# A two-layer graph attention on 8 cores: an earlier third gather, three gathers in halves, other places for the layer-1 groups, a prepared output and a moved branch

## The chip, the cores and the metric

One Trainium2 chip, 8 cores that run the same program on their own rows, with no exchange between them. The time of a run is the device time of the slowest core. TensorE is PE in the profile, VectorE is DVE, ScalarE is ACT, GpSimd is POOL, SyncE is SP.

## The reference

4096 nodes with 128 features, a sparse 0/1 adjacency (about two ones in a row), two layers with a residual around each.

```python
# layer 0
h = maximum(layernorm(x), 0)
e = (tanh(h @ W + b) @ a)[:, 0]
att = softmax of e over the neighbours of each row (mask adj > 0 and valid)
x = x + att @ (h @ W)
# layer 1
h = maximum(layernorm(x), 0)
u = (h @ W1.T + b1) @ w + bw ;  v = (h @ W2.T) @ w
att = softmax over neighbours of (u[:, None] + v[None, :])
prop = att @ h where the row has a neighbour, else h
x = x + 0.5 * prop + 0.5 * h
```

## The kernel before, in words

Each core owns 512 nodes (4 tiles of 128, `OT`). It needs layer 1 for its own nodes, and so layer 0 for them and for all their neighbours elsewhere. There are at most 7 x 128 such neighbours (`ST` = 7 slot tiles).

**Layer 0, first part (0 to 58 us).** For all 32 tiles of nodes: layer norm, projection, tanh, score, exponential. The weighted values are kept in `gmat0` as an f16 pair hi and lo, 129 + 129 columns a tile (128 features and the weight). Meanwhile the own adjacency columns are loaded (`load_own`), the own rows are summed in PSUM (`sum_own`, 16 matmuls a batch), and a list of the needed neighbours is made (`list_slots`).

**Layer 0, second part (the gathers).** For each slot tile s, POOL issues `gather(s)` (128 rows of the adjacency, 16 KB each, written as bf16) and `gather_slot(s)` (node row and own adjacency column). At s >= 2 it first waits for the landing of tile s - 2 (`AHEAD`). Only tile 6 comes in two halves with a semaphore each. POOL also computes the powers for the norms (`norm_rows(g)`), in the same queue. A landed tile is four chunks. For chunk k, PE turns 8 blocks (`turn_slots(k)`, line 1285), ACT copies them out of PSUM (`copy_chunk(k)`, line 589, 1.0 us), and PE sums them against `gmat0` (`sum_slots(k)`, line 1304). PE's order is turn(k + 2), sum(k), so the sums of a tile's last two chunks stand behind the landing of the next tile.

**Layer 1.** Tiles go in five groups: own tiles (0), slots 0 and 1 (1), slots 2 and 3 (2), slots 4 and 5 (3), slot 6 (4, `LAST`). For each, DVE collects the sums (`collect_slots`, line 848), adds rows, takes moments; POOL takes the root; ACT or DVE norms; `dots`, an exponential on ACT (`make_exp`), `weigh1`, then hi and lo values in `gmat1` (`make_hi1`, `make_lo1`), and the own adjacency columns scaled by a power of two (`scale_slots`, line 933). PE's `layer1(group)` (line 1322) adds hi and lo products into the own banks. `LAYER1_AFTER` says after how many chunks each of groups 0 to 2 comes; 3 and 4 follow after the last chunk. `finish` makes the output and SP stores it in two halves (line 372).

**General path.** A branch on a flag, `is_general`, stands at each engine's end: a register load and a compare-and-branch over a long fallback program that these inputs never need. On SP the flag is loaded early and the branch stands behind the stores.

## Time and profile before

| | us |
|---|---|
| median of 3 runs | 129.83 |
| lowest, highest | 129.42, 132.41 |
| the profiled execution: its time | 130.62 |
| its span, slowest core (5) | 128.9 |
| spans of the 8 cores | 122.5 to 128.9 |
| PE, DVE, ACT, POOL busy on core 5 | 97.0, 73.4, 57.3, 48.5 |

The span goes from the first to the last instruction of a core. The time of that execution is 1.7 us longer than the span of its slowest core. Busy time here is no bound: the last part of the span has little PE work.

### The profile page before, as it was taken

The numbers are of one execution on the slowest core, as the hardware profiler recorded it, in microseconds if no ns is written. First come the engines' busy times: TensorE is split into PE (matmuls) and PEld (weight loads), VectorE is DVE, ScalarE is ACT, GpSimd is POOL, SyncE is SP. The second block draws the span as 40 slices with busy tenths as digits, with TensorE's granted clock in tenths as the row PEclk, the third lists the DMA queues.
The fourth block names the chain that finished last, engine by engine and source line by source line (L and its number), as shares of the span: only waits on it lengthen the run. The fifth ranks groups of instructions, "written<-read, shape, count | busy, mean of one in ns | idle before, by whom it ended". The sixth has DMA issues, their size and how long they took to land.

```text
span 128.9 us, 2490 instructions; the slowest of 8 cores (122.5 to 128.9 us)
## 1 busy us (share of the span) xinstructions
PE 97.0 (75%) x886; PEld 81.4 (63%) x886; DVE 73.4 (57%) x314; ACT 57.3 (44%) x92; POOL 48.5 (38%) x74
## 2 busy tenths in 40 slices
PE   4988579999894897497595039998599999889200
PEld 4956467788583775376484037886489999778100
DVE  0578958799957652519922000658276161998870
ACT  4015157446445050108385305589944996720000
POOL 6998996964630182002274022070452000101000
PEclk9999999999999999959999955899779999999955
DMA  3889999999950039999509999999999950000011
GB/s 102 167 226 231 92 83 85 85 89 90 79 46 5 0 51 160 127 216 155 155 8 155 159 192 173 194 167 170 194 178 199 216 147 0 0 8 0 3 48 51
DMA packets 4866, 14.51 MB, mean 113 GB/s; under 512 B 560, under 2 KB 1328, under 8 KB 4080
## 3 DMA queue, kind: packets, MB, share of 16 engines
q0 software_dynamic: 2864, 11.73, 61.2%
q1 hardware_dynamic: 1984, 2.56, 7.8%
q8 instruction: 9, 0.15, 0.5%
q14 instruction: 9, 0.07, 0.2%
HBM read 27.66 MB, written 0.26 MB: 217 GB/s over the span
## 4 chain that ended last, share of the span: by engine, by line
DMA 37%; PE 21%; DVE 14%; POOL 12%; issue 8%; another core or an unknown queue 2%; ACT 2%; POOLq 0%; DVEq 0%; ACTq 0%
DMA arena<-in_adj,offsets 21%; DMA arena<-in_adj_own_t 17%; PE acc L1304 8%; PE acc L1285 4%; PE acc L1203 4%; POOL rstd L405 3%; PE acc L1322 3%; POOL h_sb L411 2%; POOL arena L400 2%; DVE stats L680 2%; POOL rstd L417 1%; DVE x L863 1%; ACT arena L545 1%; DVE sums L841 1%
## 5 line engine op out<-in xcount | busy, mean ns | idle before, releaser
L589 ACT ACTIVATE arena<-acc 128x1024 bf16<-128x1024 bf16 x28 | 28.3, 1020 | 21.6 <-PE acc L1285 20.0
L1304 PE MATMUL acc<-arena 128*128 128x258 f16 x224 | 32.2, 290 | 0.0
L1285 PE MATMUL acc<-ident_b,arena 128*128 128x128 bf16 x224 | 18.8, 233 | 10.9 <-DMA arena<-in_adj,offsets 10.0
L1285 PEld LDWEIGHTS acc<-ident_b,arena 128*128 128x128 bf16 x224 | 15.9, 105 | 13.5 <-DMA arena<-in_adj,offsets 10.9
L1304 PEld LDWEIGHTS acc<-arena 128*128 128x128 bf16 x224 | 22.2, 104 | 3.4
L1203 PE MATMUL acc<-arena 128*128 128x258 f16 x128 | 16.4, 283 | 2.7 <-ACT arena L545 2.7
L1203 PEld LDWEIGHTS acc<-arena 128*128 128x128 fp8e4 x128 | 12.7, 101 | 7.7 <-ACT arena L545 3.0
L417 POOL TENSOR_TENSOR rstd<-veps,minus_half 128x2 f32<-128x2 f32 (+2 forms) x5 | 3.8, 761 | 30.4 <-DVE veps L685 30.4
L848 DVE TENSOR_REDUCE sums<-acc 128x129 f32<-128x258 f32 x7 | 3.0, 427 | 20.0 <-PE acc L1304 20.0
L422 POOL DMA_INDIRECT arena<-in_adj,offsets x6 | 6.0, 994 | 14.8 <-DVE offsets L790 7.0
L1211 PE MATMUL acc<-ident 128*128 128x128 f32 x59 | 9.3, 326 | 1.9 <-POOL ones L439 1.9
L1211 PEld LDWEIGHTS acc<-ident 128*128 128x128 f32 x59 | 8.7, 173 | 2.4 <-POOL ones L439 1.9
L698 DVE TENSOR_SCALAR h_sb<-rows,meanvar,rstd 128x128 f32<-128x128 f32 x24 | 8.9, 424 | 1.9 <-POOL rstd L405 1.9
L524 ACT ACTIVATE hT<-acc 128x512 f32<-128x512 f32 x8 | 4.8, 597 | 10.9 <-PE acc L1165 10.8
L680 DVE BATCH_NORM_STATS2 stats<-rows 128x6 f32<-128x128 f32 x32 | 6.9, 277 | 2.9 <-DMA rows<-in_x 2.8
L405 POOL TENSOR_TENSOR rstd<-veps,minus_half 128x4 f32<-128x4 f32 x8 | 8.3, 1041 | 0.4 <-DVE veps L685 0.3
L1174 PE MATMUL acc<-hT,weights 128*128 128x512 f32 x16 | 8.4, 605 | 0.0
L1193 PEld LDWEIGHTS acc<-weights,thT 128*128 128x128 f32 x64 | 7.8, 192 | 0.8 <-DVE slots L784 0.8
L1193 PE MATMUL acc<-weights,thT 128*128 128x2 f32 x64 | 7.7, 242 | 0.6 <-DVE slots L784 0.6
L444 POOL TENSOR_TENSOR arena<-fg,arena 128x516 f16<-128x516 f32 x5 | 5.8, 1164 | 5.8 <-ACT arena L545 5.8
L1322 PE MATMUL acc<-gmat,arena 128*128 128x129 f16 x88 | 5.9, 220 | 2.7 <-DVE gmat L939 2.7
L541 ACT ACTIVATE wgt<-acc 128x4 f32<-128x4 f32 x8 | 1.4, 173 | 14.7 <-PE acc L1193 11.7
(152 smaller groups left out, 145.6 us busy)
## 6 DMA issues: line engine op xcount, KB each, us to landing
rows<-in_x SPq DMA_DIRECT2D x8, 256.0 KB, 7.6
arena<-in_adj_own_t POOLq DMA_DIRECT2D x8, 256.0 KB, 15.3
out<-sums SPq DMA_DIRECT2D x2, 128.0 KB, 2.8
weights<-in_params SPq DMA_DIRECT2D x1, 129.5 KB, 12.3
arena<-in_adj,offsets POOLq DMA_INDIRECT x8, 13.9
arena<-in_slot_rows,offsets POOLq DMA_INDIRECT x7, 14.6
weights<-in_params SPq DMA_DIRECT2D x1, 65.0 KB, 2.7
```

Source lines behind the costliest of these rows:

```text
L405: pool.tensor_tensor(rstd[0][:, cols], veps[0][:, cols], minus_half[:], ALU.pow).then_inc(rstd_ready, 1)
L422: pool.indirect_dma_start(gath[:, s, :], None, adj, node).then_inc(gath_landed[s], 16)
L589: act.activation(turned_sb[:, k % NCHUNK, :], pTurn[k % 2], ACT.Copy).then_inc(copied, 1)
L680: mark(dve.bn_stats(stats[:, r % GT, :], source[:, r, :]))
L698: dve.tensor_scalar(h_sb[:, b % 2, t, :], rows[:, r, :], meanvar[0][:, r, 0:1], rstd[0][:, r:r + 1], ALU.subtract, ALU.mult).then_inc(h_re ...
L1174: pe.matmul(pZ, w0_sb, hT[b % 2][:], start=True, stop=True).then_inc(z_done, 1)
L1193: mm = pe.matmul(pE[:, t, :], thT[:, t * P:(t + 1) * P], a1, start=True, stop=True)
L1203: mm = pe.matmul(acc[:, OWN_BANK + t, 0:2 * E1], mask_own[:, jb, t * P:(t + 1) * P], gmat0[:, jb, :], start=(jb == 0), stop=(jb == JB - 1))
L1211: pe.transpose(acc[:, bank, 0:P], ident[:], ident[:])
L1285: mm = pe.transpose(pTurn[k % 2][:, n * P:(n + 1) * P], gath[:, s, jb * P:(jb + 1) * P], ident_b[:])
L1304: mm = pe.matmul(acc[:, SLOT_BANK + s % 2, 0:2 * E1], turned_sb[:, k % NCHUNK, n * P:(n + 1) * P], gmat0[:, jb, :], start=(jb == 0), stop= ...
L1322: mm = pe.matmul(acc[:, OWN_BANK + m, 0:E1], scaled1[:, t, m * P:(m + 1) * P], gmat1[:, t, part * E1:(part + 1) * E1], start=(t == 0 and p ...
```

## The change

1. POOL issues the gather of tile 2 before it does the two norm steps, so right at the landing of tile 0. Tiles 4, 5 and 6 are gathered in halves, each half with its own semaphore, and the next issue waits for both.
2. `LAYER1_AFTER`: group 0 after chunk 13 (was 16), group 1 after 18 (was 22), group 2 after 25 (was 26). ACT's and DVE's steps for these groups move with them. `layer1` does all hi products of a group and then all lo products, and waits for lo only between the two.
3. A column of ones in `gmat0` counts each own row's neighbours (own matmuls are 259 columns instead of 258); `own_base` makes the part of the output that needs no attention sum, and `twice_rho` its coefficient. `finish` has one operation a tile instead of two. POOL masks the columns of slot 6 ahead; DVE's last scaling is then bf16 to bf16.
4. DVE's `is_general` branch stands ahead of the last two groups. They are there twice in the code, on both sides of the branch, and the side that runs is the `Else`.

```diff
-LAYER1_AFTER = {16: (0,), 22: (1,), 26: (2,)}
+LAYER1_AFTER = {13: (0,), 18: (1,), 25: (2,)}
...
+            pool.memset(gmat0[:, :, 2 * E1:2 * E1 + 1], 1.0).then_inc(degree_ones, 1)
...
             for s in range(ST):
                 if s >= AHEAD:
-                    pool.wait_ge(gath_landed[s - AHEAD], 16)
-                if s < ST - 1:
+                    all_landed(s - AHEAD)
+                if s < IN_HALVES:
                     gather(s)
                 else:
                     pool.wait_ge(idx_ready, 3)
                     gather_halves(s)
                 gather_slot(s)
-                if s == 1:
+                if s == 2:
                     pool.wait_ge(nrm_ready, 2)
...
                     norm_rows(0)
                 if s == 4:
                     norm_rows(1)
-            for group in range(2, LAST + 1):
+            norm_rows(2)
+            pool.wait_ge(slot_landed[ST - 1], 16)
+            pool.tensor_scalar(scaled1[:, T1 - 1, :], slot_raw[:, ST - 1, D:], slots[:, ST - 1:ST], None,
+                               ALU.mult).then_inc(last_masked, 1)
+            for group in range(3, LAST + 1):
                 norm_rows(group)
...
+                mark(dve.tensor_scalar(hcoef[:], acc[:, OWN_BANK:OWN_BANK + OT, 2 * E1], 0.5, 0.5, ALU.is_le, ALU.mult))
...
+            def scale_last():
+                dve.wait_ge(last_masked, 1)
+                dve.wait_ge(pow21_ready, LAST + 1)
+                dve.tensor_scalar(scaled1[:, T1 - 1, :], scaled1[:, T1 - 1, :], pow2[:, T1 - 1:T1], None,
+                                  ALU.mult).then_inc(scaled1_ready, 1)
...
+            def own_base():
+                link(dve.tensor_scalar(hcoef[:], hcoef[:], 0.5, None, ALU.add))
+                for t in range(OT):
+                    dve.scalar_tensor_tensor(out=base[:, t, :], in0=h2[:, t, :], scalar=hcoef[:, t:t + 1],
+                                             in1=x1[:, t, :], op0=ALU.mult, op1=ALU.add).then_inc(base_ready, 1)
...
             def finish():
-                mark(dve.tensor_tensor(uprod[:], x1[:, 0:OT, :], h2[:, 0:OT, :], ALU.add))
...
+                link(dve.scalar_tensor_tensor(out=rden[:], in0=acc[:, OWN_BANK:OWN_BANK + OT, D], scalar=TINY,
+                                              in1=rho2[:], op0=ALU.max, op1=ALU.mult))
                 link(dve.reciprocal(rden[:], rden[:]))
...
+                for t in range(OT):
+                    dve.scalar_tensor_tensor(out=sums[:, t, 0:D], in0=acc[:, OWN_BANK + t, 0:D],
+                                             scalar=rden[:, t:t + 1], in1=base[:, t, :], op0=ALU.mult,
+                                             op1=ALU.add).then_inc(out_ready, 1)
...
             general_on = is_general(dve)
+            steps_before = step[0]
             with dve.If(general_on > 0):
+                last_groups()
                 quick_done(dve)
...
+            with dve.Else():
+                step[0] = steps_before
+                last_groups()
...
             def layer1(group):
...
-                pe.wait_ge(lo1_ready, group + 1)
...
-                for t in GROUPS[group]:
-                    for m in range(OT):
-                        for part in range(2):
+                for part in range(2):
+                    if part == 1:
+                        pe.wait_ge(lo1_ready, group + 1)
+                    for t in GROUPS[group]:
+                        for m in range(OT):
```

POOL's queue from the second gather to the issue of the third, before; L422 is `gather`, L432 `gather_slot`, L503 and L417 the roots:

```order
L422 DMA arena<-in_adj,offsets 128x4096
L432 DMA arena<-in_slot_rows,offsets 128x640
L503 TENSOR_TENSOR nrm<-nrm,half 128x2 [waits nrm_ready]
L417 TENSOR_TENSOR rstd<-veps,minus_half 128x4 [waits var1_ready]
L422 DMA arena<-in_adj,offsets 128x4096 [waits gath_landed0]
```

The same place in the change (L430, L440, L517 and L425 are the same steps):

```order
L430 DMA arena<-in_adj,offsets 128x4096 [waits gath_landed0]
L440 DMA arena<-in_slot_rows,offsets 128x640
L517 TENSOR_TENSOR nrm<-nrm,half 128x2 [waits nrm_ready]
L425 TENSOR_TENSOR rstd<-veps,minus_half 128x4 [waits var1_ready]
L430 DMA arena<-in_adj,offsets 128x4096 [waits gath_landed1]
```

The third gather now waits only for the landing of tile 0; the roots follow it.

DVE around the collection of tile 5, before (L848 collects, L933 scales the slots, L939 makes lo, here of group 2):

```order
L933 TENSOR_SCALAR arena<-arena,pow,slots 128x512
L848 TENSOR_REDUCE sums<-acc 128x129 [waits chunk_summed]
L859 TENSOR_SCALAR rden<-sums,wexp 128x2 [waits slot_landed5,slot_landed4,slot_collected]
L860 RECIPROCAL rden<-rden 128x2 [waits dve_step]
L863 SCALAR_TENSOR_TENSOR x<-sums,rden,arena 128x128 [waits dve_step]
```

And in the change (L868 collects, L953 scales, L969 makes lo of group 2):

```order
L953 TENSOR_SCALAR arena<-arena,pow,slots 128x512
L969 TENSOR_TENSOR gmat<-fg,gmat 128x2x129 [waits hi1_ready]
L356 TENSOR_LOAD general [waits general_ready]
L356 ISA x2
L1169 COMPARE_AND_BRANCH
L868 TENSOR_REDUCE sums<-acc 128x129 [waits chunk_summed]
```

The lo of group 2 has moved ahead of the collection, and the flag's load and the branch stand between them.

POOL behind the last gather, in the change (L523 is the mask of slot 6, L425 the roots of groups 2, 3 and 4):

```order
L440 DMA arena<-in_slot_rows,offsets 128x640
L425 TENSOR_TENSOR rstd<-veps,minus_half 128x2 [waits var1_ready]
L523 TENSOR_SCALAR arena<-arena,slots 128x512 [waits slot_landed6]
L425 TENSOR_TENSOR rstd<-veps,minus_half 128x2 [waits var1_ready]
L425 TENSOR_TENSOR rstd<-veps,minus_half 128x1 [waits var1_ready]
```

Before, the three roots stood there alone.

## Rows read from the trace of the kernel before

**Rows 1.** The cores: span and mean granted TensorE clock.

```profile
core 5: 128.9 us, clock 0.922
```

**Rows 2.** Timeline of POOL, core 5: start, duration, line, [idle before <-releaser].

```profile
44.70 1.09 POOL L422 DMA_INDIRECT arena<-in_adj,offsets  x1 [7.05 <-DVE offsets L790]
...
63.63 1.01 POOL L417 TENSOR_TENSOR rstd<-veps,minus_half 128x4 f32<-128x4 f32 x1 [3.60 <-DVE veps L685]
64.83 1.01 POOL L422 DMA_INDIRECT arena<-in_adj,offsets  x1 [0.18 <-issue]
...
93.01 0.95 POOL L426 DMA_INDIRECT arena<-in_adj,offsets  x1 [0.27 <-issue]
```

**Rows 3.** Line 422, core 5, window of the gather issued at 44.70.

```profile
DMA to landing us min/median/max: 11.4/11.4/11.4
```

**Rows 4.** Line 426, core 5: both halves of tile 6.

```profile
DMA to landing us min/median/max: 11.6/12.5/13.3
```

**Rows 5.** Stretches of core 5: length, busy of each engine, PEclk, DMA share, GB/s.

```profile
63.60:67.20 3.60, 3.45 (x42) 2.99 (x43) 1.31 (x7) 2.14 (x4) 2.98 (x3) 1.00 0.01 4
67.20:91.50 24.30, 15.76 (x153) 13.19 (x150) 8.53 (x49) 14.06 (x20) 6.50 (x7) 0.86 0.98 172
```

**Rows 6.** Timeline of PE, core 5: first turns of tiles 1 and 2.

```profile
63.60 0.62 PE L1285 MATMUL acc<-ident_b,arena 128*128 128x128 bf16 x8 [1.42 <-DMA arena<-in_adj,offsets]
...
76.11 1.03 PE L1285 MATMUL acc<-ident_b,arena 128*128 128x128 bf16 x8 [6.67 <-DMA arena<-in_adj,offsets]
```

**Rows 7.** Timeline of PE, core 0: first turn of tile 1.

```profile
65.06 0.62 PE L1285 MATMUL acc<-ident_b,arena 128*128 128x128 bf16 x8 [3.60 <-DMA arena<-in_adj,offsets]
```

**Rows 8.** The chain that ended last, core 5, 106 to 110 us.

```profile
105.97 0.93 PE acc L1322 x16
106.90 0.45 PE acc L1285 x8
107.35 0.89 PE acc L1304 x8
```

**Rows 9.** Timeline of core 5 from the collection of tile 5.

```profile
109.62 0.43 DVE L848 TENSOR_REDUCE sums<-acc 128x129 f32<-128x258 f32 x1 [2.96 <-PE acc L1304]
...
116.03 0.42 DVE L848 TENSOR_REDUCE sums<-acc 128x129 f32<-128x258 f32 x1
...
120.03 0.54 DVE L933 TENSOR_SCALAR arena<-arena,pow,slots 128x512 bf16<-128x512 int32 x1
...
120.92 0.62 PE L1322 MATMUL acc<-gmat,arena 128*128 128x129 f16 x8 [1.60 <-DVE gmat L939]
...
122.33 0.61 DVE L970 SCALAR_TENSOR_TENSOR sums<-acc,rden,uprod 128x128 f32<-128x128 f32 x2
```

**Rows 10.** Lines 348, 1132, 93 and 372, core 5: DVE's branch, the exits, the stores.

```profile
L348 DVEq TENSOR_LOAD <-general x1: 712/712/712, 124.2 to 124.2; - x1
...
L1132 DVEq COMPARE_BRANCH  x1: 72/72/72, 125.2 to 125.2; - x1
...
L93 PEldq DRAIN  x1: 37/37/37, 125.3 to 125.3; - x1
L93 DVEq DRAIN  x1: 17/17/17, 128.2 to 128.2; - x1
L93 SPq COMPARE_BRANCH  x1: 38/38/38, 128.5 to 128.5; - x1
...
DMA to landing us min/median/max: 1.8/2.8/3.7
```

**Rows 11.** Line 93, core 0: the exits of SP and DVE.

```profile
L93 SPq COMPARE_BRANCH  x1: 38/38/38, 124.0 to 124.0; - x1
...
L93 DVEq DRAIN  x1: 40/40/40, 125.7 to 125.7; - x1
```

**Rows 12.** Groups by line and form, core 5: busy us, mean ns.

```profile
L444 POOL TENSOR_TENSOR arena<-fg,arena 128x516 f16<-128x516 f32 x5 | 5.8, 1164 | 5.8 <-ACT arena L545 5.8
...
L770 DVE TENSOR_SCALAR h<-h,acc 128x896 bf16<-128x896 f16 x1 | 0.5, 458 | 0.4 <-PE acc L1243 0.4
```

More of the change, by code:

```diff
@@ L232, in gat2_kernel @@
         gath_landed = [sem(f"gath_landed{n}") for n in range(ST)]
-        last_landed = sem("last_landed")
+        rest_landed = [sem(f"rest_landed{n}") for n in range(IN_HALVES, ST)]
         slot_landed = [sem(f"slot_landed{n}") for n in range(ST)]
@@ L604, in _ @@
                 make_h2(0, (t,))
-            copy_chunks(range(7, 10))
+            copy_chunks(range(7, 9))
             make_exp(0)
-            copy_chunks(range(10, 12))
+            copy_chunk(9)
             make_hi1(0)
+            copy_chunk(10)
+            scale_own1(0)
+            scale_own1(1)
+            copy_chunk(11)
+            scale_own1(2)
+            scale_own1(3)
             copy_chunk(12)
@@ L1006, in _, with last_groups @@
                     spread_ww()
+            def last_groups():
+                collect_slots(5)
+                add_rows(3)
+                centre_last(3)
+                norm_last(3)
+                weigh1(3)
+                scale_slots(3)
+                make_lo1(3)
+                collect_slots(6)
+                add_rows(LAST)
+                centre_last(LAST)
+                norm_last(LAST)
+                weigh1(LAST)
+                copy_hi1(LAST)
+                scale_last()
+                make_lo1(LAST)
+                finish()
             look_at_weights()
```

115 lines of the change are left out of this document (52 added, 63 removed).

## The prediction, made before the changed kernel ran

> **What bounds the kernel now.** I read the cores first, then the engines' waits, then the timeline around the longest of them. The slowest core is core 5, 128.9 us [rows 1]. From 44.7 us on the kernel lives on the gathers. POOL issues tile 0 at 44.70 and it lands 11.4 us later, at 56.1 [rows 2, 3]. At that moment tile 2 could be issued, but POOL has the roots ahead of it in its queue and comes to it at 64.83, right behind the root of group 0 at 63.63 [rows 2]. Tile 1 lands at 63.6 [rows 6], and the DMA engines then stand still: share 0.01 from 63.6 to 67.2 [rows 5]. PE pays for it with 6.67 us of waiting until tile 2 lands at 76.1 [rows 6], and then runs at the lower clock for a while: the mean granted clock of 67.2 to 91.5 is 0.86 [rows 5]. From tile 2 on the queue is never empty (share 0.98 [rows 5]). The last half lands at 93.01 + 13.3 = 106.3 [rows 2, 4], so four tiles took 30.2 us, 7.55 us each.
>
> PE is not far behind as a bound. A chunk costs a turn of 0.45 and a sum of 0.89 [rows 8], so a tile costs 5.4 us, and groups 0, 1 and 2 another 1.9, 0.9 and 0.9 (16 matmuls in 0.93 [rows 8]; group 0 has four tiles and so 32). Whole tiles, waits and the low clock have left PE with a backlog: the collection of tile 6 comes at 116.03 [rows 9], 9.7 us behind the last landing.
>
> Then comes a serial tail of 12.9 us, from 116.03 to the end. It has two parts: DVE, ACT, POOL and PE in turn until SP issues the second store at 124.8, and the way out [rows 10]. On the way out DVE branches over the fallback at 125.2 and is through at 128.2, 2.9 us later; SP is through at 128.5, since the second store, issued at 124.8, landed after 3.7 us and the first after 1.8 [rows 10]. On core 0 SP was through at 124.0 and DVE at 125.7 [rows 11]: there DVE's branch alone sets the end, 1.7 us behind the output.
>
> **Part 1, the gathers.** Tile 2 is issued at 56.1 instead of 64.83, while tile 1 is under way, and the gap goes. Two issues with their slot rows take 2.5 us of POOL ahead of the roots, so the roots can start at 58.6; that of group 0 is only wanted at 63.6, at no cost. Then five tiles follow tile 1 back to back. At 7.55 us a tile core 5 would have its last landing at 63.6 + 37.8 = 101.4. With all eight cores streaming at once I take 7.7; the first pair on core 5, 56.1 to 63.6, took 7.5, and the far end is that the memory gives no more in all than before, so that nothing lands earlier than 106.3. The core that decides is then one whose tile 1 lands latest, like core 0 at 65.1 [rows 7]: 65.1 + 38.5 = **103.6**. The gain on core 5 is larger than on the others, and the maximum over cores only gets what the second slowest leaves. Halves cost POOL one more issue of 1.2 us (0.95 and 0.27 [rows 2]) on tiles 4 and 5 (hidden, each waits for a landing anyway) and let PE start 3 us before a tile is complete.
>
> What is late next is PE. From the landing of tile 2, at 65.1 + 7.7 = 72.8, it has 20 turns, 22 sums and groups 0 to 2: 9.0 + 19.6 + 3.7 = 32.3 us, done by 105.1 if never idle at the full clock. Bound to the landings it is done 5.4 us after the last (below), at 109.0. So it has 3.9 us of slack, which absorbs a stretch of up to 7.8 us at half the clock.
>
> One wait is added here. The root of group 2 stands behind the issue of tile 6's three gathers (3.6 us) on POOL, and ACT now wants it right after chunk 18, about 2 us after tile 4 has landed. ACT then stands still for some 2.5 us with copy 19 behind it, and PE with turn 21. PE would be waiting for tile 5's halves for most of that. Between 0 and 1.1 us; I take 0.3.
>
> **Part 2, from the last landing to the collection of tile 6.** Call the last landing 0; the first half lands 2.9 us earlier (1.2 between the issues and 1.7 between the times to landing [rows 2, 4]). PE turns and sums two chunks of it by -0.3, and DVE collects tile 5. The chain of group 3 on DVE took 109.62 to 116.03 = 6.4 us [rows 9], so DVE is free for tile 6 at 6.1. PE itself needs turn 26, sum 24, group 2, turn 27 and three sums, 0.45 + 0.89 + 0.93 + 0.45 + 2.7 = 5.4. ACT's exponential of group 3 stands behind the last copy, done at 2.7 + 1.1 = 3.8, where DVE's chain wants it at 3.9. So 6.3 with a little rub: the collection of tile 6 is at 103.6 + 6.3 = **109.9**.
>
> POOL's mask of slot 6 waits for its rows, some 0.7 us after the last half. With 1.2 us, the price of the 516-wide operation in [rows 12], it is over at 1.9, ahead of the root of group 3, wanted at 2.4. Twice that price would delay this root by 0.7. I take 0.2.
>
> **Part 4, the branch in mid-program.** The load of the flag and the branch take 1.0 us (124.2 to 125.2) and what follows it 2.9 [rows 10]. DVE must be through with them when tile 5 is summed. Before, it idled 2.96 us there [rows 9]. The exponential of group 2 now comes one chunk (1.34) earlier, and hi two chunks earlier, while lo (0.43) stands ahead of the branch. That leaves 2.96 + 1.34 - 0.43 = 3.9 for 3.9 of cost. So it costs nothing if all goes as at the quiet end, up to 3.9 if nothing hides it; I take 0.4. The row shows a jump over the fallback that lasts 2.9 us. The Trainium skill (Runtime: NRT & Kernel Launch, Instruction fetch mechanics) speaks against this part: a taken branch to a page outside the window of two must wait for a DMA fetch of that page. The trace agrees on the jump at the end; what it costs among gather packets no row shows. With the whole stall exposed by that rule the sum would be 3.5 higher, and with the cover that the rows give it is as below.
>
> **Part 3 and the tail.** Before, the collection of tile 6 to the second issue of the store is 124.8 - 116.0 = 8.8. The last scaling took 0.54 for 512 elements from int32 [rows 9]. A 16-bit one of 896 took 0.46 [rows 12]; in proportion that is 0.26 for 512, without any scaling 0.46, and I take the middle, 0.36: -0.2. The Trainium skill (VectorE: DVE Perf Modes, The perf-mode tier table) puts a bf16 scalar operation in SBUF at the fourfold rate; an estimate from its 693 ns for 2048 elements is about 0.3 us, and the sum would be 0.1 lower by it. Four of the 8 last matmuls (0.62 [rows 9]) run before lo is ready: -0.3. `finish` had 0.8 from the last matmul to the first output operation and then 2.4 for eight operations in pairs of 0.61 [rows 9]; now some 0.5 and four operations in 1.2: -1.5. That leaves 6.8. Behind the issue come 1.8 for the store and 0.3 for SP: 8.9. PE has its own way out: on core 5 it was through 4.4 us after the start of its last group (120.92 to 125.3 [rows 9, 10]), and that start is now 4.4 after the collection, 8.8 in all. I take **9.2** for the later of the two, against 12.9. On the other cores the tail was about as long, so this part, 3.7 us, counts on all. Most of it, 1.7 to 2.0, comes from the branch that no longer stands at the end.
>
> The extra own column is a 258th more of PE's own sums, under 0.1 us, the memset on POOL 0.1, `own_base` 1.4 us on DVE while it waits for landings: 0.1 together.
>
> **The sum.** 103.6 + 6.3 + 9.2 + 0.3 + 0.2 + 0.4 + 0.1 = 120.1 us span. The profiled run's time was 1.7 above its span: 121.8, against 130.62. The median of the runs is 0.8 lower than the profiled run, so 121.0. **I predict 121.0 us**, 6.8% less. A measurement of this kernel can tell about 2% from no change.
>
> **The rivals.**
> *The branch is not covered.* The jump takes as long as it likes among gather packets, or group 2 is late. For it: slack and price are equal on paper. It then delays the collection of tile 5 by up to 3.9 instead of 0.4: 124.5. Chance 0.14.
> *The memory is the bound, not the issue.* For it: the share is 0.98 already. Against it: the 7.55 us a tile hold with all eight cores streaming. The last landing stays at 106.3 as on core 5: 2.7 more than forecast, 123.7. Chance 0.12.
> *PE stays at 1.2 GHz, slower than before.* Turns and sums would cost twice (1.03 for a turn against 0.62 [rows 6]). Each us in that state costs half a us once the 3.9 of slack are gone. To lose all of the 8.8 gained takes 25 us at the low level of the 37 between 72.8 and 109.9, to be 2% slower 31. All of it would give 32.3 x 2 + 72.8 and the tail, some 145 us. Against it: the low level came after a wait of 6.67 us [rows 6], and the waits left are 2.3 us between tiles 1, 2 and 3 and about 1 later. Chance of slower at all 0.04, of slower by 2% 0.03.
> *The gain stops short*, by a mixture of the small waits above (mask, root of group 2, a low stretch): within 2% of before, 0.07.
>
> The forecast itself, 118 to 123.5, has 0.58, and better than 118 has 0.05. The range for 8 in 10 is 117.5 to 125.5: it takes in both uncovered cases. Faster by over 2% 0.89, within 2% 0.08, slower 0.03.
>
> **What would show each step.** The issue of tile 2 within 0.3 us of tile 0's landing, no stretch without DMA before the last landing, the last landing at 101 to 104. PE's waits for landings all under 2.5 us, and a collection of tile 6 about 6.3 us behind the last landing, not 9.7. On DVE, the exit no later than SP's, and the wait before the collection of tile 5 ended by PE, not by the branch. From that collection to the end 9.2. I would be wrong if the landings end at 106, if DVE resumes after the branch later than PE's sum of tile 5, or if the granted clock is under 0.85 after 73 us.

## The result, and the profile after

The changed kernel takes 123.85 us in the median of 10 runs, against 130.25 for the kernel before in 10 runs beside them. The ratio is 0.956 (95% interval 0.950 to 0.961): 4.4% faster, where 6.8% was forecast. The forecast time was 121.0 and its range 117.5 to 125.5; the narrower 118 to 123.5, given a chance of 0.58, was missed by 0.35. The profiled execution took 123.2 us with a span of 121.4, so 1.8 lie outside the span.

In some executions the cores of one die show a lower granted clock and take some per cent longer: medians in microseconds count every execution, ratios and what I call the clean median leave such executions out, and from the profiled executions of e3, e4, e7, e8 and e12, where one die was disturbed, I use only distances inside a core. The clean median of the changed kernel is 123.2 us (10 executions, with e11 below), that of the kernel before 130.1 (17, beside the experiments).

The slowest cores, beside [rows 1]:

```profile
core 2: 121.1 us, clock 0.930
...
core 5: 121.4 us, clock 0.965
...
core 7: 121.2 us, clock 0.946
```

POOL on core 5, with the same columns as [rows 2]. L430 is the gather, L517 and L425 are the roots:

```profile
44.68 1.11 POOL L430 DMA_INDIRECT arena<-in_adj,offsets  x1 [6.81 <-DVE offsets L809]
...
56.45 0.94 POOL L430 DMA_INDIRECT arena<-in_adj,offsets  x1 [6.98 <-DMA arena<-in_adj,offsets]
...
58.85 0.72 POOL L517 TENSOR_TENSOR nrm<-nrm,half 128x2 f32<-128x2 f32 x1 [0.24 <-DVE nrm L827]
63.23 1.01 POOL L425 TENSOR_TENSOR rstd<-veps,minus_half 128x4 f32<-128x4 f32 x1 [3.66 <-DVE veps L704]
64.53 1.01 POOL L430 DMA_INDIRECT arena<-in_adj,offsets  x1 [0.28 <-DMA arena<-in_adj,offsets]
```

The third gather was issued at 56.45 instead of 64.83, right at a landing, and the roots followed behind it. Stretches of core 5, columns as in [rows 5]:

```profile
63.60:67.20 3.60, 2.90 (x25) 2.51 (x26) 0.48 (x3) 1.78 (x3) 2.62 (x3) 0.70 1.07 186
67.20:91.50 24.30, 21.63 (x256) 18.88 (x254) 12.05 (x60) 18.07 (x25) 10.04 (x10) 0.97 1.01 186
```

The hole in the transfers is gone: the share is 1.07 where it was 0.01. PE was busy 21.6 of 24.3 us instead of 15.8, at a mean granted clock of 0.97 instead of 0.86. PE's waits for landings on core 5, beside [rows 6]:

```profile
64.30 0.62 PE L1328 MATMUL acc<-ident_b,arena 128*128 128x128 bf16 x8 [2.25 <-DMA arena<-in_adj,offsets]
71.86 0.62 PE L1328 MATMUL acc<-ident_b,arena 128*128 128x128 bf16 x8 [0.40 <-DMA arena<-in_adj,offsets]
...
79.53 0.62 PE L1328 MATMUL acc<-ident_b,arena 128*128 128x128 bf16 x8 [1.80 <-DMA arena<-in_adj,offsets]
```

The 6.67 us wait became one of 0.40. That holds for core 5. On six other cores the first such wait, for tile 1, was still 2.85 to 4.04 us; the later ones were 2.62 at most (core 2). The last half of tile 6 was issued at 88.79 and took this long to land, which is 102.0 (line 434, that issue alone; compare [rows 4]):

```profile
DMA to landing us min/median/max: 13.2/13.2/13.2
```

From the collection of tile 4 to the end on core 5, beside [rows 9]. L994 begins `twice_rho`, L868 collects, L969 makes lo, L960 is the new last scaling, L1006 the output:

```profile
98.53 0.18 DVE L994 RECIPROCAL rho<-rho 128x4 f32<-128x4 f32 x1 [2.85 <-ACT rho L647]
...
98.94 0.43 DVE L868 TENSOR_REDUCE sums<-acc 128x129 f32<-128x258 f32 x1
...
101.78 0.42 DVE L969 TENSOR_TENSOR gmat<-fg,gmat 128x258 f16<-128x258 f32 x1
105.16 0.43 DVE L868 TENSOR_REDUCE sums<-acc 128x129 f32<-128x258 f32 x1 [2.97 <-issue]
...
111.23 0.42 DVE L868 TENSOR_REDUCE sums<-acc 128x129 f32<-128x258 f32 x1
...
115.24 0.35 DVE L960 TENSOR_SCALAR arena<-arena,pow 128x512 bf16<-128x512 bf16 x1
...
116.80 1.13 DVE L1006 SCALAR_TENSOR_TENSOR sums<-acc,rden,h_sb 128x128 f32<-128x128 f32 x4
```

The 2.97 us are "issue": DVE waited for nothing but its own branch. The branch (L1169), the stores (L380) and the exits (L95) of core 5, beside [rows 10]:

```profile
L1169 DVEq COMPARE_BRANCH  x1: 72/72/72, 102.4 to 102.4; - x1
...
L380 SPq DMA_DIRECT2D out<-sums x2: 402/984/1567, 117.4 to 118.0; - x2
...
DMA to landing us min/median/max: 2.9/3.0/3.0
...
L95 DVEq DRAIN  x1: 1161/1161/1161, 116.8 to 116.8; - x1
...
L95 PEldq DRAIN  x1: 38/38/38, 120.6 to 120.6; - x1
L95 SPq COMPARE_BRANCH  x1: 38/38/38, 121.0 to 121.0; - x1
```

DVE is out early now, but SP waits for a store that lands 3.0 us after its issue (118.0 + 3.0 = 121.0), and PE is out only 0.4 earlier.

One table by distances carries the rest. Each number is a mean over the 8 cores of one profiled execution: the last landing, how far the collection of tile 6 is behind it (lag), the distance between the collections of tiles 3 and 4, 4 and 5, 5 and 6, and from that of tile 6 to the end of the span (tail). The experiments named in it follow below.

| kernel | last landing | lag | 3-4 | 4-5 | 5-6 | tail |
|---|---|---|---|---|---|---|
| before | 103.6 | 9.2 | 6.4 | 6.29 | 6.41 | 12.6 |
| changed | 101.2 | 8.2 | 6.92 | 6.47 | 6.10 | 10.0 |
| e11, changed again | 101.2 | 8.4 | 6.93 | 6.32 | 6.16 | 9.9 |
| e1, branch at the end | 101.1 | 7.3 | 6.96 | 5.26 | 6.18 | 9.9 |
| e10, e1 again | 101.1 | 7.1 | 6.96 | 5.22 | 6.32 | 10.0 |
| e2, branch a tile earlier | 101.1 | 12.8 | 10.6 | 6.85 | 6.07 | 9.9 |
| e3, old gather order | 103.7 | 9.2 | 7.1 | 6.35 | 6.13 | 9.8 |
| e4, before + early gather | 101.4 | 9.4 | 6.1 | 6.29 | 6.41 | 12.6 |
| e5, flag loaded early | 101.4 | 8.2 | 6.92 | 5.82 | 6.17 | 9.8 |
| e6, e1 without groups 0, 1 | 101.1 | 6.6 | 7.1 | 5.8 | 6.28 | 10.4 |
| e9, e1 + three moves | 100.8 | 7.3 | 6.11 | 5.60 | 6.25 | 10.1 |

### The profile page after: what moved, and what is told of

It reads as the page before. It is cut to its first block, busy times and chain, and to the rows that moved or that the text cites. A ratio compares the mean times of both kernels' runs of the same rounds, so it can differ in the third digit from the quotient of the medians.

```text
span 121.4 us, 2499 instructions; the slowest of 8 cores (116.8 to 121.4 us)
## 1 busy us (share of the span) xinstructions
PE 94.9 (78%) x886; PEld 79.9 (66%) x886; DVE 72.5 (60%) x315; ACT 57.3 (47%) x92; POOL 52.6 (43%) x78
## 4 chain that ended last, share of the span: by engine, by line
PE 33%; DVE 28%; DMA 15%; issue 9%; ACT 4%; POOL 4%; another core or an unknown queue 2%; DVEq 0%; POOLq 0%; ACTq 0%
DMA arena<-in_adj,offsets 12%; PE acc L1347 9%; PE acc L1246 6%; DVE stats L699 5%; DVE h_sb L717 5%; PE acc L1328 5%; PE acc L1215 3%; PE acc L1234 3%; DVE meanvar L702 3%; DMA rows<-in_x 3%; DVE fg L750 2%; POOL rstd L425 2%; PE acc L1367 2%; DVE x L883 2%
## 5 line engine op out<-in xcount | busy, mean ns | idle before, releaser
L1347 PE MATMUL acc<-arena 128*128 128x258 f16 x224 | 30.4, 281 | 0.0
L1347 PEld LDWEIGHTS acc<-arena 128*128 128x128 bf16 x224 | 21.3, 100 | 2.9
L1328 PE MATMUL acc<-ident_b,arena 128*128 128x128 bf16 x224 | 18.0, 227 | 5.6 <-DMA arena<-in_adj,offsets 4.5
L1328 PEld LDWEIGHTS acc<-ident_b,arena 128*128 128x128 bf16 x224 | 15.2, 102 | 8.1 <-DMA arena<-in_adj,offsets 5.3
L1246 PE MATMUL acc<-arena 128*128 128x259 f16 x128 | 16.0, 278 | 2.8 <-ACT arena L563 2.8
L425 POOL TENSOR_TENSOR rstd<-veps,minus_half 128x2 f32<-128x2 f32 (+2 forms) x5 | 4.2, 840 | 18.9 <-DVE veps L704 18.9
L868 DVE TENSOR_REDUCE sums<-acc 128x129 f32<-128x258 f32 x7 | 3.0, 427 | 14.7 <-PE acc L1347 11.7
L430 POOL DMA_INDIRECT arena<-in_adj,offsets x4 | 4.0, 1002 | 14.3 <-DMA arena<-in_adj,offsets 7.3
L434 POOL DMA_INDIRECT arena<-in_adj,offsets x6 | 5.8, 959 | 9.9 <-DMA arena<-in_adj,offsets 5.3
L1367 PEld LDWEIGHTS acc<-gmat,arena 128*128 128x128 bf16 x88 | 5.3, 97 | 6.2 <-DVE gmat L969 2.0
```

The lines of the kernel that those rows point to most:

```text
L425: pool.tensor_tensor(rstd[1][:, cols], veps[1][:, cols], minus_half[:, 0:len(GROUPS[group])], ALU.pow).then_inc(rstd1_ready, 1)
L1246: mm = pe.matmul(acc[:, OWN_BANK + t, 0:2 * E1 + 1], mask_own[:, jb, t * P:(t + 1) * P], gmat0[:, jb, 0:2 * E1 + 1], start=(jb == 0), stop ...
L1328: mm = pe.transpose(pTurn[k % 2][:, n * P:(n + 1) * P], gath[:, s, jb * P:(jb + 1) * P], ident_b[:])
L1347: mm = pe.matmul(acc[:, SLOT_BANK + s % 2, 0:2 * E1], turned_sb[:, k % NCHUNK, n * P:(n + 1) * P], gmat0[:, jb, 0:2 * E1], start=(jb == 0) ...
L1367: mm = pe.matmul(acc[:, OWN_BANK + m, 0:E1], scaled1[:, t, m * P:(m + 1) * P], gmat1[:, t, part * E1:(part + 1) * E1], start=(t == 0 and p ...
```

## The experiments

**e1, e10 and e11: the moved branch alone undone, twice, and the changed kernel again.**

```diff
-            general_on = is_general(dve)
-            steps_before = step[0]
+            last_groups()
+            general_on = is_general(dve)
             with dve.If(general_on > 0):
-                last_groups()
                 quick_done(dve)
...
-            with dve.Else():
-                step[0] = steps_before
-                last_groups()
```

> The changed kernel with one part undone: VectorE loads the flag and branches over the fallback at the end of its program again, and goes straight from the low part of group 2 to the collection of tile 5. Theory A (the branch in mid-program is uncovered on the slowest cores): on core 5 of the changed kernel the sum of tile 5 was ready about 103.9 us and VectorE came back from the branch at 105.16, so the collection of tile 5 comes about 1.2 us earlier here and the finish too; but behind the finish stand 1.0 for flag and branch and 2.9 for the jump, which end later than the store. Net, the time is within 0.7 us of the changed kernel (123 to 124.6). Theory B (as predicted blind: the branch in mid-program costs nearly nothing and 1.7 to 2.0 are saved at the end): 1.7 to 2.0 us slower than the changed kernel, about 125.6.

Measured 122.69 us (6 runs), against 130.81 for before. Core 5, the collections of tiles 4 to 6:

```profile
98.36 0.43 DVE L868 TENSOR_REDUCE sums<-acc 128x129 f32<-128x258 f32 x1
...
103.54 0.43 DVE L868 TENSOR_REDUCE sums<-acc 128x129 f32<-128x258 f32 x1 [1.93 <-PE acc L1343]
...
109.62 0.42 DVE L868 TENSOR_REDUCE sums<-acc 128x129 f32<-128x258 f32 x1
```

The wait is ended by PE again, and it is 1.93 us long: that is all the cover the branch has at this place. Its exits, core 5:

```profile
L1169 DVEq COMPARE_BRANCH  x1: 72/72/72, 116.1 to 116.1; - x1
...
L95 PEldq DRAIN  x1: 38/38/38, 118.7 to 118.7; - x1
L95 DVEq DRAIN  x1: 17/17/17, 119.0 to 119.0; - x1
L95 SPq COMPARE_BRANCH  x1: 38/38/38, 119.1 to 119.1; - x1
```

DVE, with its branch back at the end, is through 0.1 us before SP has its store. The tail is 9.9 us, like the 10.0 of the changed kernel. So the moved branch saved nothing at the end.

To have the two kernels on one chip I ran both again.

> The kernel with VectorE's branch back at the end once more, beside the changed kernel and the others on one chip. Theory A (the branch in mid-program made the collection of tile 5 late by 1.0 to 1.7 us on every core, and saved 0.1 to 0.3 at the end): 0.7 to 1.2 us faster than the changed kernel, collections of tiles 4 and 5 5.2 us apart. Theory B (the branch in mid-program is a gain): 1.7 to 2.0 slower.

> The changed kernel itself, on the chip of the three beside it. By all theories 123.9 with the spread of its first runs; collections of tiles 4 and 5 6.2 to 6.9 us apart, the last collection 6.6 to 10 us behind the last landing.

Branch at the end: 122.95 us, ratio to before 0.946 (0.940 to 0.952). Changed kernel: 123.70, ratio 0.949 (0.941 to 0.956). The intervals overlap. With all executions the medians are 122.76 (12) and 123.85 (16), 1.1 us apart, but the clean medians, 122.7 (9) and 123.2 (10), are only 0.6 apart, so the time of the slowest core does not settle it. The mean core does: averaged over the 8 cores and the clean executions, the span is 118.5 us with the branch at the end, in e1 and in e10 alike, and 119.6 in the changed kernel and in e11. The moved branch costs the average core 1.1 us. The traces show where, in the distance of the collections of tiles 4 and 5: 5.2 us with the branch at the end (5.18 to 5.75 on the 16 cores of two executions), 6.2 to 6.9 in the changed kernel (also 16). Theory B of e1 and e10 is out.

**e2: the branch one tile earlier.**

In VectorE's order of steps (the edit moves these six steps behind the branch):

```diff
+            (flag and branch here)
             twice_rho()
             collect_slots(4)
             dots(2)
             weigh1(2)
             scale_slots(2)
             make_lo1(2)
-            (flag and branch here)
             collect_slots(5)
```

> The changed kernel with the flag and the branch of VectorE one tile earlier, ahead of the doubled rho and the collection of tile 4, where VectorE waits 2.85 us for ScalarE's rho on every core. Theory A (the branch is what VectorE comes late from on cores 2, 5 and 7): the jump lies in that wait, the collection of tile 5 is ended by PE on all cores and comes about 1.2 us earlier on cores 2, 5 and 7; the time falls by 0.8 to 1.2 us, to about 122.8. Theory B (PE's sum of tile 5 comes just as late): no change, 123.85 within 0.3. Theory C (the jump is longer among more gather packets, over 4 us): the collection of tile 4 is late instead and the time rises by up to 1 us.

127.93 us, 4.1 slower than the changed kernel (clean median 127.4, 4.2 slower): the third theory, by much more than it said. Core 1, where both halves of tile 6 were in flight:

```profile
L1169 DVEq COMPARE_BRANCH  x1: 72/72/72, 91.2 to 91.2; - x1
...
97.94 0.18 DVE L994 RECIPROCAL rho<-rho 128x4 f32<-128x4 f32 x1 [7.48 <-issue]
...
98.35 0.43 DVE L868 TENSOR_REDUCE sums<-acc 128x129 f32<-128x258 f32 x1
```

The jump took 6.7 us there, and 3.9 to 6.7 over the cores, against 2.8 to 3.5 in the changed kernel, where the branch falls at 97.2 to 102.4, at most 2.9 us before the core's last landing. Same branch, same fallback; what differs is the transfers under way, and that one more tile's steps stand behind the branch.

The DMA rows of the trace tell the two apart. Behind every branch of VectorE in these two kernels comes one packet of kind `instruction`, 8 KB, on queue 14. On core 1 of e2 there is none of any kind `instruction` from 91.3 to 96.0, only 219 gather packets; the 8 KB came from 96.11 to 96.44, and VectorE went on at 97.94. On core 5 of the changed kernel it came from 103.37 to 103.71, 1.0 us behind the branch. Queue and kind, packets, MB and share, first core 1 of e2 from 91.3 to 96.0 and from 96.0 to 96.5, then core 5 of the changed kernel from 103.3 to 103.8:

```profile
q0 software_dynamic: 219, 0.80, 103.3%
```

```profile
q14 instruction: 1, 0.01, 4.0%
```

```profile
q14 instruction: 1, 0.01, 4.3%
```

On all 16 cores of the two kernels VectorE goes on 1.4 to 1.6 us after the end of this packet. What varies is how long after the branch the packet starts: 1.0 to 1.4 us in the changed kernel, 2.0 to 4.9 in e2. So the longer jump is a longer wait for this packet, while 158 to 325 gather packets start. The Trainium skill (Runtime: NRT & Kernel Launch, Instruction fetch mechanics) says that a branch out of the resident pages waits for a DMA fetch; the longer jump among gathers agrees with it.

**e5: only the flag loaded earlier.**

```diff
+            general_on = is_general(dve)
             twice_rho()
             collect_slots(4)
...
-            general_on = is_general(dve)
             steps_before = step[0]
```

> The changed kernel, with VectorE's load of the flag (1.0 us with its register work) moved ahead of the doubled rho, where VectorE waits 2.85 us for ScalarE; the branch itself stays ahead of the collection of tile 5. In the changed kernel on core 5 the branch was at 102.4, VectorE back at 105.16, and tile 5 summed at 103.95; with the branch at the end the same collection came at most 5.2 us after that of tile 4 instead of 6.2. Theory A (what the branch costs there is flag and jump in VectorE's own row, 2.75 of it the jump): the collection of tile 5 follows that of tile 4 after 5.2 to 5.4 on cores 2, 5 and 7 too, the time falls by 0.8 to 1.1 us, to about 122.9. Theory B (the earlier branch meets the last gather packets, and its jump grows as in the run with the branch a tile earlier, where it took 5 to 7 us instead of 2.75): no gain, or up to 2 us slower.

124.44 us, ratio 0.949 (0.939 to 0.958): no change that can be told. The distance 4-5 fell from 6.4 to 5.82, half of what was expected. The branch came 0.9 us earlier on every core (2.5 instead of 3.4 us behind the collection of tile 4), and part of that was lost to longer jumps: on core 6, whose last landing was at 103.1, the branch at 101.6 took 3.9 us, on core 3 the one at 103.6 took 2.8. Between the theories.

**e3 and e4: the gathers.** e3 is the changed kernel with the old order of gathers, e4 the kernel before with the new order alone.

```diff
 e3, in the changed kernel:
-IN_HALVES = 4
+IN_HALVES = 6
-                if s == 2:
+                if s == 1:
 e4, in the kernel before:
-                if s == 1:
+                if s == 2:
```

> The changed kernel with the gathers in the old order: the third gather behind the norm roots and the root of group 0, and only the last tile in halves. Last landing on core 5 as in the kernel before, about 106.5. Theory A (in the changed kernel the last landing no longer sets the end, since PE works almost without a pause from the landing of tile 3 on): the collection of tile 6 comes at about 112.7 on core 5, 6.3 behind the last landing, only 1.5 us later than the 111.2 of the changed kernel; time 125 to 126. Theory B (the end follows the last landing at the lag that the changed kernel shows on core 5, 9.2): collection at 115.7, time 4.3 us longer, about 128.

> The kernel before with one part of the change alone: the third gather is issued at the first landing, ahead of the norm roots and the root of group 0. Theory A (the hole in the gathers was what set the end, and the clock with it): tile 2 lands about 72 instead of 76.1, the last half about 103, and the time falls by 3 to 3.5 us to about 126.8; the other parts of the change then give the remaining 3. Theory B (PE or VectorE behind it set the end, and most of the gain is in the tail): under 1.5 us faster.

Measured 127.90 us for e3 and 127.21 for e4, with 130.81 for before. In e4 the mean of the last landings moves from 103.6 to 101.4, while lag and tail stay nearly the same (9.4 and 12.6). In e3 landings and lag are those of before (103.7 and 9.2), and the tail is 9.8. So the early gather gives 3.6 us on its own and the rest of the change 2.9, about the 6.4 measured together. By the clean medians (126.1 for e4 and 126.6 for e3, three executions each, against 130.1) they are 4.0 and 3.5, of 6.9 together: each part is worth 3 to 4 us, and the noise does not allow more. The rest was not divided further by runs; the shorter tail, 12.6 to 9.8, accounts for 2.8 of it. For e3 the two medians, 127.9 and 126.6, do not decide between theory B's 128 and theory A's 125 to 126. Neither had the right picture: with the late gathers comes the lag of the kernel before, 9.2, neither my 6.3 nor a fixed distance. What PE still has to do when the last tile lands depends on when the tiles before it landed.

**e12: halves for the last tile only** (`IN_HALVES = 6`).

> The changed kernel with only the last tile gathered in halves. Theory A (halves of tiles 4 and 5 let PE start 3 us before a tile is complete, but PE has a backlog from tile 3 on, so that the start of tiles 4 and 5 is not what it waits for): within 0.5 us of the changed kernel. Theory B (the halves feed PE while it waits and keep its clock up): 1 to 2 us slower, with waits of PE for whole tiles 4 and 5 of 1 us and more.

124.19 us, ratio 0.953 (0.947 to 0.959), beside 0.949 of the changed kernel on the same chip (clean medians 123.7, and 123.2 for the changed kernel). Theory A. The halves of tiles 4 and 5 are worth less than can be told.

**e6: is PE the bound?** The kernel of e1 without the matmuls of groups 0 and 1.

```diff
-LAYER1_AFTER = {13: (0,), 18: (1,), 25: (2,)}
+LAYER1_AFTER = {25: (2,)}
```

> The kernel with VectorE's branch back at the end, and with the matmuls of layer-1 groups 0 and 1 left out (2.8 us of PE's time; their part of the output is missing). Theory A (from the landing of tile 3 on PE is the bound; it is done with the sums of tile 6 some 28.2 us after that landing, and the last landing comes too early to matter): the collection of tile 6 comes 2.3 to 2.8 us sooner after the landing of tile 3, some 25.5 us behind it, and the time is about 120.2 against 122.7. Theory B (the end follows the last landing): the collection stays 7 to 8 us behind the last landing and the time within 0.5 us of 122.7.

122.84 us, ratio 0.944 (0.936 to 0.952), the same as e1's: theory B in the time. (The lag fell by 0.8 and the tail grew by 0.6, which I did not follow up.) PE, with 2.8 us less to do, waits again behind tile 3: on five cores for landings, on the other three 1.2 to 1.5 us for one of ScalarE's copies. Core 4, PE at the halves of tiles 5 and 6, and the last collection:

```profile
93.06 0.62 PE L1324 MATMUL acc<-ident_b,arena 128*128 128x128 bf16 x8 [1.35 <-DMA arena<-in_adj,offsets]
...
99.45 0.62 PE L1324 MATMUL acc<-ident_b,arena 128*128 128x128 bf16 x8 [0.78 <-DMA arena<-in_adj,offsets]
```

```profile
108.92 0.42 DVE L868 TENSOR_REDUCE sums<-acc 128x129 f32<-128x258 f32 x1
```

The lag is 6.1 to 7.0 on all cores, mean 6.6. That is the 6.3 of the prediction: the time from the last landing when nothing is left over from before. PE's work on top of it costs e1 0.8 and the branch another 0.9, together the 8.2 of the changed kernel (1.3 for the branch between e10 and e11). The distance 3-4 did not shrink although group 1 was gone from it, so something other than PE sets it. The row at 98.53 above has it: VectorE waits 2.85 us for ScalarE's rho and collects tile 4 right behind the two steps on it, on all cores of the changed kernel and of e6.

**e8 and e9: the chain between the collections of tiles 3 and 4.** ScalarE on core 5 of the changed kernel:

```profile
92.11 1.02 ACT L607 ACTIVATE arena<-acc 128x1024 bf16<-128x1024 bf16 x1 [1.33 <-PE acc L1328]
95.71 0.49 ACT L584 ACTIVATE h<-x,nbias,rstd 128x128 f32<-128x128 f32 x1 [2.58 <-DVE nbias L891]
96.11 1.00 ACT L607 ACTIVATE arena<-acc 128x1024 bf16<-128x1024 bf16 x1
```

The relu of group 2 waits for its bias, with copy 19, the copies after it and rho behind it. e8 moved other things (group 1 on PE behind chunk 20, the doubled rho behind lo of group 2):

```diff
-LAYER1_AFTER = {13: (0,), 18: (1,), 25: (2,)}
+LAYER1_AFTER = {13: (0,), 20: (1,), 25: (2,)}
-            twice_rho()
             collect_slots(4)
...
             make_lo1(2)
+            twice_rho()
```

> The kernel with VectorE's branch back at the end, and two moves in the queues: group 1 of layer 1 stands after chunk 20 instead of 18 on PE, and the doubled rho behind the low part of group 2 on VectorE instead of ahead of the collection of tile 4. Theory A (they each cost PE something in the changed kernel: 1.86 us of waiting for the low part of group 1 on core 5, 0.43 on core 7; 0.2 to 0.4 us of VectorE ahead of the collection of tile 4): the collection of tile 4 follows that of tile 3 after 6.2 to 6.5 us instead of 6.92, no wait of PE for the low part of group 1; time 0.3 to 0.8 below the 122.7 with the branch alone. Theory B (PE is bound by the sum of its work and ScalarE's copies, where only the order changes): no change, within 0.3 of 122.7.

123.53 us, ratio 0.950 (0.944 to 0.957): theory B. The distance 3-4 went from 6.92 to 6.77 on most cores, where PE's sum of tile 4 now ends the wait, only 0.15 us ahead of where rho had ended it, and 4-5, which now holds group 1, from 5.2 to 6.32. e9 moved the relu itself:

```diff
-            copy_chunks(range(17, 19))
-            make_h2(2, (0,))
-            copy_chunk(19)
-            make_h2(2, (1,))
-            copy_chunk(20)
             act.wait_ge(u_ready, 1)
             act.activation(rho[:], ushift[:], ACT.Exp).then_inc(rho_ready, 1)
+            copy_chunks(range(17, 20))
+            make_h2(2, (0,))
+            copy_chunk(20)
+            make_h2(2, (1,))
             copy_chunk(21)
...
+            make_lo1(1)
             collect_slots(3)
             add_rows(2)
-            make_lo1(1)
```

> The kernel with VectorE's branch back at the end, and three moves: on ScalarE the first relu of group 2 stands behind copy 19 instead of ahead of it (it waited 2.1 to 2.6 us for the bias of group 2 there, with copy 19 behind it), rho stands ahead of copy 17, and on VectorE the low part of group 1 ahead of the collection of tile 3 instead of behind it and the rows of group 2. Theory A (the collection of tile 4 comes 6.92 us after that of tile 3 on every core because of that chain: collection of tile 3, rows of group 2, root, bias, relu, copy 19; PE's own work in the stretch is four chunks of 1.33 and group 1, 0.93, together 6.27): the distance falls to 6.2 to 6.4, PE has no wait for the low part of group 1, the collection of tile 6 comes 6.3 to 7.0 us behind the last landing instead of 6.5 to 8.6, and the time is 0.5 to 0.8 below that of the kernel with the branch alone. Theory B (the next wait, PE's for halves of tiles 5 and 6, takes its place): the distance falls but the lag and the time stay within 0.3.

The collections of tiles 3 and 4 on core 3:

```profile
93.06 0.43 DVE L867 TENSOR_REDUCE sums<-acc 128x129 f32<-128x258 f32 x1 [0.43 <-PE acc L1342]
99.37 0.43 DVE L867 TENSOR_REDUCE sums<-acc 128x129 f32<-128x258 f32 x1 [2.48 <-PE acc L1342]
```

The distance 3-4 fell to 6.31 as said, so a chain through ScalarE's queue is what set it. The three moves were made together; e8 shows that taking rho away alone gives 0.15, so that most of the 0.6 belongs to the other two, and they were not tested apart. But 122.75 us, ratio 0.945 (0.940 to 0.951), is the time of e10 (0.946): on four cores the next distance grew to 5.6 to 6.3 and the mean lag stayed at 7.3. Theory B. By its median e9 is 1.1 us (0.9%) under the changed kernel, by the clean median (122.6) 0.6, no more than the branch alone.

**e7: the exit.** PE's branch ahead of group 3, and one store instead of two.

```diff
-            for half_of in (slice(0, OT // 2), slice(OT // 2, OT)):
+            for half_of in (slice(0, OT),):
...
-            layer1(NORM_ON_DVE)
-            keep_clock(0, CLOCK_LAST)
-            layer1(LAST).then_inc(layer1_summed, 1)
-
             general_on = is_general(pe)
             with pe.If(general_on > 0):
+                last_sums()
                 quick_done(pe)
...
+            with pe.Else():
+                last_sums()
```

`last_sums` holds the three lines taken out, with 4 for `CLOCK_LAST`.

> The changed kernel with two edits of its end: PE loads the flag and branches before group 3 of layer 1 (after its last sum), with 4 instead of 18 operations to keep the clock; and SyncE stores the four output tiles in one DMA. In the changed kernel three things ended together on core 5: the store landed 3.0 us after its second issue (121.0), PE was out of its branch at 120.6, VectorE long before. Theory A (store and PE's branch are the bound of the exit): the one store lands 1.8 to 2.3 after its issue, and the time falls by 0.6 to 1.0 us. Theory B (PE's jump of 3.4 to 3.9 us now delays group 3, and group 4 behind it): no gain or up to 1 us slower.

124.16 us, ratio 0.948 (0.941 to 0.955), tail 9.9: no gain that can be told. Core 2:

```profile
L1387 PEldq COMPARE_BRANCH  x1: 3485/3485/3485, 109.8 to 109.8; - x1
...
L95 PEldq DRAIN  x1: 475/475/475, 117.0 to 117.0; - x1
...
L95 SPq COMPARE_BRANCH  x1: 38/38/38, 121.7 to 121.7; - x1
...
L380 SPq DMA_DIRECT2D out<-sums x1: 625/625/625, 119.1 to 119.1; - x1
...
DMA to landing us min/median/max: 2.6/2.6/2.6
```

PE is out 4.7 us before SP, so PE's branch is no bound here, and the end is output plus landing: the single store starts with the last output and lands 2.6 later, as late as the second of two (the tails are 9.9 and 10.0). Theory A's size for the store (1.8 to 2.3) was wrong.

## Why the prediction was right or wrong

**The gathers: right in kind, too cautious in size.** The third gather goes out at the landing, nothing runs dry, and behind tile 1 no wait of PE for a landing exceeds 2.62 us (core 2). The waits for tile 1 itself were forecast wrong: all were to be under 2.5 us, and they were 2.85 to 4.04 on cores 0, 1, 2, 4, 6 and 7. Tile 1 is issued as it was before ([rows 7] has 3.60 for core 0). The last landing was forecast at 103.6 for the slowest core and came at 103.1 at the latest; on core 5, which decided, at 102.0. Against the 106.3 of [rows 2, 4] that is 4.3 us where I counted 2.7. Tile 1 landed at 64.3 on core 5 instead of the 65.1 that I started from, and five tiles took 37.7 instead of 38.5.

**From the last landing to the collection of tile 6: this is the step that failed.** Forecast 6.3, and 0.9 for small waits, measured 9.2 on core 5 (111.23 - 102.0), 8.2 in the mean. e6 shows that 6.3 is what remains with slack before it (6.6). The slack of 3.9 us that I gave PE was not there, for two reasons. The traces part them: PE turns the first chunk of the last half (chunk 26) some time after the landing, and the collection follows at a distance. Means over the 8 cores:

| kernel | last landing to turn 26 | turn 26 to the collection |
|---|---|---|
| changed, e11 | 0.9, 1.2 | 7.3, 7.3 |
| e1, e10 | 1.0, 0.8 | 6.4, 6.3 |
| e9 | 0.9 | 6.4 |
| e6, less work for PE | 0.25 | 6.3 |

The second column is the 6.3 of the forecast, right to 0.1, with 1.0 on top where the branch stands in mid-program. The first column is PE's backlog, which I had put at nothing. It is PE's work, since it nearly goes in e6. On core 5 of the changed kernel the two are 1.9 and 7.3.

*The branch.* I had it covered by 2.96 + 1.34 - 0.43 = 3.9 us of DVE's idle time. e1 measures the cover: 1.93. Two terms were wrong. Group 2 stood between the sums of tiles 4 and 5 and the change moves it behind them, so the distance that PE leaves shrinks from 6.29 to 5.2, which I did not subtract. And the 1.34 for the earlier exponential did not come: DVE's own work between the collections went only from 3.33 (6.29 - 2.96) to 3.26, lo of group 2 included. 3.9 - 1.1 - 0.9 = 1.9. On the other side the load of the flag (101.5 to 102.3) overlaps group 2's last scaling and lo (lo from 101.78 to 102.19), and only some 0.2 of it stands alone, but the branch waits for it: e5, without it there, branches 0.9 us earlier. The account closes on every core: the branch comes 3.41 or 3.42 us behind the collection of tile 4 and the jump takes 2.81 to 3.45, together the 6.22 to 6.86 between the collections, where the kernel with the branch at the end has 5.18. So the branch made the collection of tile 5 late by 1.0 to 1.7 on every core. The rival "the branch is not covered" is what happened, at 1.1 to 1.2 us in the mean instead of up to 3.9. On some cores the trace names PE as what ended that wait; core 3 shows how little that says. The branch was at 97.2, chunk 23 was summed in the row at 97.93, DVE came at 100.69:

```profile
97.93 1.05 PE L1347 MATMUL acc<-arena 128*128 128x258 f16 x8
98.82 0.61 PE L1328 MATMUL acc<-ident_b,arena 128*128 128x128 bf16 x8
```

```profile
100.69 0.43 DVE L868 TENSOR_REDUCE sums<-acc 128x129 f32<-128x258 f32 x1 [3.61 <-PE acc L1347]
```

*PE's backlog and the waits between the queues.* I put the wait of ACT behind POOL's queue at 0.3. ACT does stand still, for 2.58 us on core 5, but POOL's queue has no part in it (POOL idled 3.68 us before that root): the chain is the collection of tile 3, the rows, root and bias of group 2, then the relu. With e9 it costs 0.6 us between two collections, and removing it left the backlog at 0.9. On core 5 PE also waited 1.86 us for the low part of group 1, which DVE makes only behind the collection of tile 3; on core 7 it was 0.43, on the others none.

Together: from the collection of tile 3 to that of tile 6 the kernel before takes 19.1 us, the changed one 19.5 and e1 18.4. The other parts of the change gain 0.7 in this stretch, and the branch loses 1.1.

**The tail: 3.7 us forecast, 2.7 measured on core 5** (12.9 to 10.2), 2.6 in the mean. `finish` went as said: the first of its operations at 116.39 and the last over at 117.93, 1.5 us, where it took 3.1 before (121.66 to 124.77, the end of [rows 9]). The last scaling took 0.35 for a forecast 0.36, and the hi products start 0.14 us before lo is ready. Wrong were two terms. The store: I took 1.8 for its landing from [rows 10], and it was 2.5 to 3.2 (the same rows have 3.7 for the second store, which I did not follow). The shorter `finish` brings the two issues to 0.5 us of each other (1.2 before), so that 256 KB are under way together. e7 has the same 256 KB in one store, and they take 2.6 on all eight cores. There no 16 KB `instruction` packet falls into the store; in the changed kernel one of 0.9 to 1.5 us does on every core, as PE's branch now comes just ahead of the store. The store lands later where that packet is longer: 2.63 with 0.95 us (core 2), 3.18 with 1.47 (core 0). I take that for the rest, up to 0.6; no run tests it alone. And the branch: I gave it 1.7 to 2.0 of this part. The tails of e1 and e10 give it nothing (9.9 and 10.0, against 10.0 and 9.9 of the changed kernel in two executions), since on core 5 store, PE's exit and DVE's exit end within 0.4 us of each other in e1, and store and PE's exit in the changed kernel, once `finish` is short. Each had 1.7 to 2.0 only as long as the others were earlier.

**Other steps.** POOL's mask took 1.57 us instead of 1.2 and delayed nothing. The clock: forecast 0.85 or more behind 73 us; on core 5 it was 0.97 from 67.2 to 91.5 and 1.00 behind, and from 73 us to the collection of tile 6 it rounds to 1.00 on all eight cores. The rivals "the memory is the bound" and "PE stays at 1.2 GHz" are out. e3 and e4 say what the parts are worth: the early gather and the rest 3 to 4 us each, the halves of tiles 4 and 5 too little to tell, the moved branch no gain, and on the average core a loss of 1.1.

**The sum.** Span of core 5: 102.0 + 9.2 + 10.2 = 121.4, forecast 103.6 + 6.3 + 9.2 + 1.0 = 120.1. Errors of -1.6, +1.9 (against 6.3 and the 1.0) and +1.0 make 1.3. Nearly all the rest of the 2.85 is the median: 0.65 above the profiled execution, where I had taken 0.8 below. That the sum is only 1.3 off is partly luck: landings earlier than forecast hide 1.6 of the 2.9 lost behind them. And the forecast price closest to 123.85, the 123.7 of "the memory is the bound", had the wrong cause.

**What stays open.** How much of the average core's 1.1 us for the branch reaches the slowest core and so the time: the intervals of e10 and e11 overlap, and the clean medians are 0.6 apart. The lag of e9 stays at 7.3 with two known delays gone because PE's backlog is as long as in e1: 0.9 us in the mean, 0.1 to 2.2 on single cores. On core 3 PE waits for no landing after tile 3's and turns chunk 26 at 104.44, 0.98 us behind the landing; the collection follows 6.3 later. No run shortens that backlog without taking work away. The places of the groups, the mask on POOL and the prepared output were not undone one by one.

## What to carry to other kernels

Before you move a branch, a load or any fixed cost into an idle stretch, work out how long that stretch will be in the changed kernel: other parts of the same change had shortened this one from 2.96 to 1.93 us. A branch over a long fallback cost most here while gathers filled the DMA queues, so put it where transfers are over or let it end beside something that is as late anyway. When several things end within half a microsecond, taking one away gains next to nothing; price the end by its second latest member. And add up a delay core by core: the time of the slowest core hid a loss that the mean of the eight showed.

## What the hardware showed that I had not expected

- The same jump of DVE took 2.8 to 3.5 us near or behind the last landing (changed kernel; 4.2 once, on core 5 of e7, 2.0 us before that landing), and 3.9 to 6.7 with both halves of the last tile in flight (e2). In both it ended 1.4 to 1.6 us after an 8 KB `instruction` packet. PE's jump took 3.3 to 4.1 us, in the changed kernel and in e7.
- The output of 256 KB landed 2.6 us after the last issue as one store (e7, all cores), and 2.6 to 3.2 as two 0.5 us apart (changed kernel; 2.6 on core 2). The second issue of the two took SP 0.6 to 1.6 us, the first 0.4.
- In e7 PE stood still for 2.84 us on core 1 before group 3. Then the granted clock was at the lower level, 1.2 GHz, for nearly the whole last stretch, and the last 8 matmuls took 1.05 us instead of 0.63, as on cores 0, 5 and 6. On core 2, after 3.08 us of standing still, it stayed at 2.4 GHz through the last matmuls. e7 also has 4 instead of 18 operations to keep the clock, and no run tells the two apart. The row before and during on core 1, columns as above:

```profile
111.00:114.40 3.40, 0.59 (x6) 0.27 (x4) 3.16 (x14) 0.72 (x2) 0.00 (x0) 1.00 0.02 5
115.30:119.20 3.90, 2.11 (x16) 1.44 (x13) 2.41 (x13) 0.29 (x1) 0.55 (x1) 0.51 0.01 2
```
